# A gated delta rule over 64 steps: loop bodies against one written-out block, the weight split in one or two parts, and the identity of a correction added by VectorE or by TensorE

### What is the reference?

```python
def _L0_attn_a_ref(hidden_states, W_qkvz, W_ba, conv_weight, A_log, dt_bias, norm_weight, W_out):
    qkvz = (hidden_states @ W_qkvz).reshape(Bb, Ss, NUM_K, 2 * DK + 2 * RATIO * DV)
    ...
    mixed = jax.nn.silu(jnp.transpose(conv, (0, 2, 1)))
    ...
    q = _l2norm(q) * DK ** (-0.5)
    k = _l2norm(k)
    g = -jnp.exp(A_log) * jax.nn.softplus(a + dt_bias)
    beta = jax.nn.sigmoid(b)
    def step(state, inp):
        qt, kt, vt, gt, bt = inp
        state = state * jnp.exp(gt)[..., None, None]
        pred = jnp.einsum('bhk,bhkv->bhv', kt, state)
        delta = (vt - pred) * bt[..., None]
        state = state + kt[..., None] * delta[..., None, :]
        out = jnp.einsum('bhk,bhkv->bhv', qt, state)
        return (state, out)
    ...
    core = core * jax.lax.rsqrt(var + EPS) * norm_weight * jax.nn.silu(z)
    return core.reshape(Bb, Ss, VAL_DIM) @ W_out
```

### What does the change do?

The loop and its blocks become one block in which all 64 steps are written out, with no clear and no barrier between them; the semaphores count through. The split of a head's weight becomes items W0 (columns 0 to 511, for q, k and v, split one step early) and W1 (columns 512 to 767, for z) in the orders of ScalarE and GpSimd, and z waits for its own part. TensorE adds the correction's identity to the sum in PSUM with one more matmul for each half, and ScalarE copies the result out, where VectorE added and copied. The orders of all four engines are rearranged, and some items are taken by halves or by single taps. Semaphores with consecutive numbers are cleared by one instruction, in every phase.

```diff
-    for s in sems:
-        nc.gpsimd.sem_clear(s)
+    nums = sorted(set(s.num for s in sems))
+    while nums:
+        n = 1
+        while n < len(nums) and nums[n] == nums[0] + n:
+            n += 1
+        nc.gpsimd.sem_clear(range(nums[0], nums[0] + n))
+        nums = nums[n:]
...
+    part = lambda half: slice(4 * P, WCOLS) if half else slice(0, 4 * P)
+
+    def split_hi(act, half):
+        nc.scalar.activation(wh[:, :, part(half)], wr[:, :, part(half)], ACT.Copy).then_inc(M["w_hi"].handle, 1)
+
+    def split_lo(pool, h, half):
+        M["w_hi"].wait(pool, h, half + 1)
+        nc.gpsimd.tensor_tensor(wl[:, :, part(half)], wr[:, :, part(half)], wh[:, :, part(half)].bitcast(F32), ALU.subtract
+                                ).then_inc(M["w_lo"].handle, 1)
...
-                M["w_hi"].wait(pe, s.weights, 1)
-                M["w_lo"].wait(pe, s.weights, 1)
+                M["w_hi"].wait(pe, s.head, 1)
+                M["w_lo"].wait(pe, s.head, 1)
...
         elif name in ("z0", "z1"):
             h = int(name[1])
+            M["w_hi"].wait(pe, s.head, 2)
+            M["w_lo"].wait(pe, s.head, 2)
...
                 nc.tensor.matmul(b3(xbank[h]), core.nident_h, tt[:, hs(h), :], start=True, stop=False)
+                nc.tensor.matmul(b3(xbank[h]), core.ident_h, tile_of(core.ident_h, HU), start=False, stop=False)
...
+        elif name == "F":
+            for h in halves:
+                M["p_mm"].wait(act, s.k, F_AT + h + 1)
+                M["u_mm"].wait(act, s.k - 1, N_AT + h + 1)
+                nc.scalar.activation(pm[:, hs(h), :], b3(xbank[h]), ACT.Copy).then_inc(M["f_ready"].handle, 1)
...
+        elif name in ("W0", "W1"):
+            half = int(name[1])
+            h = s.head if half else s.head + 1
+            if s.c == (0 if half else CHUNKS - 1) and 0 < h < NUM_K:
+                act.wait_ge(w_loaded, 16 * (h + 1))
+                M["pm_mm"].wait(act, s.k - half, USE["z1" if half else "v1"] + 1)
+                split_hi(act, half)
...
-        elif name == "F":
-            for h in halves:
-                M["p_mm"].wait(dve, s.k, F_AT + h + 1)
-                nc.vector.tensor_tensor(pm[:, hs(h), :], b3(xbank[h]), tile_of(core.ident, HU), ALU.add
-                                        ).then_inc(M["p_ready"].handle, 1)
...
+        elif name in ("W0", "W1"):
+            half = int(name[1])
+            h = s.head if half else s.head + 1
+            if s.c == (0 if half else CHUNKS - 1) and 0 < h < NUM_K:
+                M["pm_mm"].wait(pool, s.k - half, USE["z1" if half else "v1"] + 1)
+                split_lo(pool, h, half)
...
     ORDER = {engine: [item.split() for item in order.replace("\n", " ").split("|")] for engine, order in dict(
-        tensor="""c ks|p q|c qs.0|i D|i KK|p k|p v0|p v1|c qs.1|c dl.0|i E|c dl.1|i P0|c o.0|i T0|c o.1|i P1|
-            p sum|i T1|c s.0|i P2|c s.1|i T2|p z0|i P3|p kt|i T3|c gt.0|i P4|c gt.1|i T4|c out.0|i P5|i TR0|
-            c out.1|i T5|p z1|p kc|i TR1|i F|p vt0|p vt1|i N""",
-        vector="""c ks|c qs.0|p qc|i KK|i B|p kc_|c qs.1|p qg|c dl.0|i S|p kg|c dl.1|i V0|i P0|c o.0|c o.1|i V1|i P1|
-            p v0c|p sum|i V2|i P2|c s|i V3|i P3|c ga|i V4|i P4|p v0g|p v1c|i P5|p z0|p kt|p v1g|p z1|i F|c out""",
-        scalar="""p q|p q0|i D|p k|p k0|p qt|p kt_|p sqq|p v0|p v00|p sqk|i T0|c osq.0|i T1|p v1|c osq.1|i T2|
-            p v10|i T3|p v0t|c gt|i T4|p z0|p v1t|i TR0|i T5|p z1|i TR1|p kc|p vt0|p vt1|i N""",
-        gpsimd="""p q|i D0|p k|i BH.0|p v0|i BH.1|i BL.0|c ss|c d2.0|i BL.1|c d2.1|i PT.0|c ro.0|p v1|c ro.1|i PT.1|
-            p sum""").items()}
-
-    def slots(engine, stage, runs, extra, order):
-        for slot, run in enumerate(runs):
-            extra(engine, slot)
+        tensor="""c ks.0|p q|c ks.1|i D|c qs.0|i KK|c qs.1|p k|p v0|p v1|i E|c dl.0|i P0|c dl.1|i T0|c o.0|i P1|c o.1|
+            p sum|i T1|c s|i P2|p z0|i T2|i P3|p kt|i T3|c gt.0|i P4|c gt.1|i T4|c out.0|i P5|i TR0|c out.1|
+            i T5|p z1|p kc|i TR1|i F|p vt0|p vt1|i N""",
+        vector="""c ks|p qc|i KK.0|c qs.0|i KK.1|i B.0|c qs.1|i B.1|p kc_|i S|p qg|i V0|i P0|c dl|p kg|i V1|c o.0|
+            p v0c.1|i P1|c o.1|p v0c.2|c s.0|i V2|i P2|p v0c.3|p sum|c s.1|c ga.0|i V3|i P3|c ga.1|i V4|i P4|
+            p v0g|p v1c|i P5|p z0|p kt|p v1g|c out.0|p z1|c out.1""",
+        scalar="""p q|p q0|i D.0|p W1|i D.1|p k|p k0|p qt|p kt_|p sqq|p v0|p v00|i T0|p sqk|p v1|c osq.0|p W0|i T1|
+            p v10|c osq.1|p v0t|i T2|i T3|c gt|i T4|p z0|i TR0|i T5|p v1t|p z1|i TR1|i F.0|p kc|i F.1|p vt0|
+            p vt1|i N""",
+        gpsimd="""p q|i D0.0|p k|i D0.1|c ss.0|p W1|i BH|p v0|p v1|c ss.1|c d2.0|i BL|c d2.1|i PT.0|c ro|p W0|p sum|
+            i PT.1""").items()}
+
+    def slots(engine, stage, extra, order):
+        for t in range(STEPS + 2):
+            extra(engine, t)
+            run = {strand: Step(t - back) for strand, back in (("p", 0), ("i", 1), ("c", 2)) if 0 <= t - back < STEPS}
             for strand, name in order:
                 if strand in run:
-                    name, _, half = name.partition(".")
-                    stage(engine, name, run[strand], (int(half),) if half else range(HALVES))
-
-    def block_of(runs, i, first=False, last=False):
-
-        split_at = (0,) if first else (2, 6)
-        splits = split_at[:1] if last else split_at
-
-        with nc.Block() as block:
-            @block.sync
-            def _(sp):
-                if first:
-                    sp.dma_start(wr[:, :, :], w_in[0, :, :, :]).then_inc(w_loaded, 16)
-                    sp.dma_start(nwt[:, :], nw_in).then_inc(nw_loaded, 16)
-                    sp.dma_start(wor[:, :, :], wout_in[0, :, :, :]).then_inc(wo_loaded, 16)
-                    M["w_hi"].wait(sp, 0)
-                    M["w_lo"].wait(sp, 0)
-                    sp.dma_start(wr[:, :, :], w_in[1, :, :, :]).then_inc(w_loaded, 16)
-                    sp.wait_ge(nw_loaded, 16)
-                    sp.wait_ge(wo_loaded, 16)
-                    sp.wait_ge(w_loaded, 32)
-                    return
-                one = lambda src, at: src[at, :, :, :] if isinstance(at, int) else \
-                    src[bass.ds(at, 1), :, :, :].rearrange("a p k n -> p (a k) n")
-                sp.dma_start(wor[:, :, :], one(wout_in, 2 * i + 1)).then_inc(wo_loaded, 16)
-                if not last:
-                    M["w_hi"].wait(sp, 0)
-                    M["w_lo"].wait(sp, 0)
-                    sp.dma_start(wr[:, :, :], one(w_in, 2 * i + 2)).then_inc(w_loaded, 16)
-                    M["wo_ready"].wait(sp, 0)
-                    sp.dma_start(wor[:, :, :], one(wout_in, 2 * i + 2)).then_inc(wo_loaded, 16)
-                    M["w_hi"].wait(sp, 1)
-                    M["w_lo"].wait(sp, 1)
-                    sp.dma_start(wr[:, :, :], one(w_in, 2 * i + 3)).then_inc(w_loaded, 16)
-                    sp.wait_ge(w_loaded, 32)
-                sp.wait_ge(wo_loaded, 16 if last else 32)
-
-            def scale_wo(act, par, load):
-
-                act.wait_ge(wo_loaded, 16 * (load + 1))
-                if load == 1:
-                    M["out_mm"].wait(act, CHUNKS - 1)
-                nc.scalar.activation(wo[:, par, :, :], wor[:, :, :], ACT.Copy, scale=nwt[:, 0:1]
+                    name, _, part = name.partition(".")
+                    stage(engine, name, run[strand], (int(part),) if part else range(HALVES))
...
+    with nc.Block() as block:
+        @block.sync
+        def _(sp):
+            sp.dma_start(wr[:, :, :], w_in[0, :, :, :]).then_inc(w_loaded, 16)
+            sp.dma_start(nwt[:, :], nw_in).then_inc(nw_loaded, 16)
+            sp.dma_start(wor[:, :, :], wout_in[0, :, :, :]).then_inc(wo_loaded, 16)
+            for h in range(1, NUM_K):
+                M["w_hi"].wait(sp, h - 1)
+                M["w_lo"].wait(sp, h - 1)
+                sp.dma_start(wr[:, :, :], w_in[h, :, :, :]).then_inc(w_loaded, 16)
+                M["wo_ready"].wait(sp, h - 1)
+                sp.dma_start(wor[:, :, :], wout_in[h, :, :, :]).then_inc(wo_loaded, 16)
+            sp.wait_ge(nw_loaded, 16)
+            sp.wait_ge(wo_loaded, 16 * NUM_K)
+            sp.wait_ge(w_loaded, 16 * NUM_K)
...
+            def row(pool, h):
+                for m in ("ga_ready", "d2_ready", "qs_ready", "d1_ready", "r_ready", "s_scaled"):
+                    M[m].wait(pool, CHUNKS * (h - 1) - 1)
+                nc.gpsimd.tensor_copy(tabk[:, h % 2, :], tab[:, h, :]).then_inc(M["fact_ready"].handle, 1)
+
+            def extra(pool, t):
+                if t == 0:
+                    row(pool, 0)
+                    nc.gpsimd.memset(tt[:, :, :], 0.0).then_inc(M["zeroed"].handle, 1)
+                    nc.gpsimd.memset(ut[:, :, :], 0.0).then_inc(M["zeroed"].handle, 1)
+                    split_lo(pool, 0, 0)
+                    split_lo(pool, 0, 1)
+                    M["zeroed"].wait(pool, 0)
+                if t and head_at(t, 1) > 0:
+                    row(pool, head_at(t, 1))
...
```

(116 more changed lines are left out.)

50 lines of the change are left out of this document (removed).

### What did one profiled run look like?

One profiled execution on the slowest core, in us unless ns is written; L12 is line 12 of the kernel. 1 busy time (PEld: TensorE's weight loads), 2 busy tenths in 40 slices (PEclk: granted clock), 3 DMA queues, 4 the chain that ended last, 5 costly groups with the idle time before them and its releaser, 6 DMA issues. The chain is left out here.

```text
span 5107.6 us, 115745 instructions
## 1 busy us (share of the span) xinstructions
PE 4345.9 (85%) x46054; PEld 3512.6 (69%) x46054; DVE 3308.5 (65%) x6041; ACT 1936.2 (38%) x4093; POOL 1883.2 (37%) x2065
## 2 busy tenths in 40 slices
PE   4788888888888888888888888689998688699998
PEld 4677677677677677677677677577787344477777
DVE  3777777777777777777777778454555455354454
ACT  2444444444444444444444444222222233122222
POOL 1343444344354343444434434233332211133332
PEclk8888898888888888888888889699999789599999
DMA  1000000000000000000000000000000000000000
GB/s 37 4 10 8 4 10 8 4 10 8 4 10 8 4 10 8 4 10 8 4 10 2 10 2 2 30 17 26 26 15 17 1 1 1 30 27 16 27 15 17
DMA packets 20856, 59.67 MB, mean 12 GB/s; under 512 B 4176, under 2 KB 11216, under 8 KB 18128
## 3 DMA queue, kind: packets, MB, share of 16 engines
q1 hardware_dynamic: 20304, 52.09, 3.0%
HBM read 49.98 MB, written 2.10 MB: 10 GB/s over the span
## 5 line engine op out<-in xcount | busy, mean ns | idle before, releaser
L812 DVE SCALAR_TENSOR_TENSOR d_cv<-d_raw,d_tabk,d_cv 128x512 f32<-128x512 f32 x768 | 689.6, 898 | 85.8 <-ACT d_cv L720 67.7
L995 POOL TENSOR_TENSOR d_bh<-d_gm,cf 128x512 f16<-128x512 f32 x128 | 194.5, 1519 | 1117.2 <-DVE d_gm L861 1117.2
L1520 POOL TENSOR_TENSOR f_eil<-f_ea,f_eih 128x512 fp32r<-128x512 f32 x256 | 330.1, 1291 | 711.0 <-ACT f_eih L1489 711.0
L1580 DVE SCALAR_TENSOR_TENSOR f_ea<-f_eth,f_bank 128x512 f32<-128x512 f32 x256 | 176.2, 688 | 468.8 <-ACT f_eth L1503 468.8
L1503 ACT ACTIVATE f_eth<-f_bank 128x512 f32<-128x512 f32 x256 | 153.0, 598 | 794.5 <-PE f_bank L222 794.5
L222 PE MATMUL f_bank<-f_xh,f_guh 128*128 128x512 f32 x1024 | 415.4, 406 | 33.5 <-PEq L112 19.9
L222 PE MATMUL f_bank<-f_xl,f_guh 128*128 128x512 f32 x1024 | 407.0, 397 | 0.0
L222 PE MATMUL f_bank<-f_xh,f_gul 128*128 128x512 f32 x1024 | 403.9, 394 | 0.0
L222 PE MATMUL a_bank<-a_xh,a_wh 128*128 128x512 f32 x512 | 234.2, 457 | 140.6 <-issue 116.2
L1535 PE MATMUL f_bank<-f_dph,f_eih 128*128 128x256 f32 x1024 | 331.6, 324 | 13.7 <-POOL f_eil L1520 13.7
L710 ACT ACTIVATE d_raw<-a_bank 128x512 f32<-128x512 f32 x256 | 151.8, 593 | 425.0 <-PE a_bank L222 423.9
(11 more groups left out here) (305 smaller groups left out, 12321.3 us busy)
## 6 DMA issues: line engine op xcount, KB each, us to landing
f_gur<-in_gu SPq DMA_DIRECT2D x16, 1024.0 KB, 4.9
a_wr<-in_w SPq DMA_DIRECT2D x16, 768.0 KB, 4.2
f_dpr<-in_dp SPq DMA_DIRECT2D x16, 512.0 KB, 5.7
a_wor<-in_wout SPq DMA_DIRECT2D x16, 256.0 KB, 4.0
x<-in_x SPq DMA_DIRECT2D x1, 2048.0 KB, 8.4
f_sel<-in_sel SPq DMA_DIRECT2D x16, 128.0 KB, 2.1
out_x<-x SPq DMA_DIRECT2D x1, 2048.0 KB, 7.5
b_wr<-in_wqk SPq DMA_DIRECT2D x1, 1024.0 KB, 4.8
```

Source lines behind the costliest of these rows:

```text
L812: m = nc.vector.scalar_tensor_tensor(y, raw[:, blk, :, j:j + P], tap(s.par, blk, j), y, ALU.mult, ALU.add)
L995: nc.gpsimd.tensor_tensor(bh[:, hs(h), :], bn[:, hs(h), :], tile_of(core.ident, HU), ALU.add).then_inc(M["bh_ready"].handle, 1)
L1520: nc.gpsimd.tensor_tensor(il[:, g, :], a3[:, m % 2, :], ih[:, g, :].bitcast(F32), ALU.subtract).then_inc(M["il"].handle, 1)
L1580: nc.vector.scalar_tensor_tensor(a1[:, m % 2, :], th[:, m % 2, :], 1.0, bank[m % 2][:, :], ALU.add, ALU.mult).then_inc(M["a1"].handle, 1)
```

### What were the times without the change?

| | before |
|---|---|
| median of 3 runs | 5111.76 us (5110.31 to 5112.7) |
| the profiled execution's own time | 5109.28 us |
| its span | 5107.6 us |
| mean granted TensorE clock | 0.885 |
| TensorE matmul busy | 4345.9 us (85%) |
| VectorE busy | 3308.5 us (65%) |
| ScalarE busy | 1936.2 us (38%) |
| GpSimd busy | 1883.2 us (37%) |
| instructions | 115745 |

### Faster or slower?

Faster: a run takes 5.7% less time than it did.

The kernel after takes 4814.93 us (median of 4, 4810.89 to 4825.75) against 5111.03 us: a ratio of 0.9427, with an interval of 0.9407 to 0.9446. 296 us are gone, where 242 were forecast. The profiled execution has a span of 4824.0 us against 5107.6.

The account below looks back on a forecast made before the run. TensorE was taken to bound a plain step. From 5111.8 us: less 102 (boundaries), 143 (splits) and 10 (clears), plus 30 (extra matmul), less 16 (orders), about 4870 us; range 4800 to 4930.

Parts of the forecast that it names:

- TensorE bounds a plain step: In a step with no block boundary or weight split, 44.8 us, TensorE is the bound, busy for 41.0 us.
- The new orders: In each of the 64 steps they fill part of TensorE's 3.8 us idle: a quarter microsecond, 16 us saved.
- most waits only move: Most TensorE waits in a plain step belong to the chain between engines and only move; hence only 16 us saved.
- The eight block boundaries: Steps across a block boundary take 12.7 us more than plain ones; writing out removes eight, 102 us saved.
- the clears at the phase ends: At the ends of the phases, clearing ranges instead of single semaphores saves an estimated 10 us.
- The 15 weight splits: Steps beginning with a weight split take 9.5 us more; moved into idle time for 15 of 16 heads, 143 us saved.
- The extra matmul and the copy by ScalarE: In each step's correction, one more 512-column matmul per half costs 0.4 to 0.76 us, about 30 us; ScalarE is no bound.

### Why the number was right and most of its reasons were not

The main cause of the 296 us is the new set of orders, the fixed sequences in which each engine issues its items. Put into the old kernel alone, with nothing else of the change, they took it from 5110 to 4924.61 us, a gain of 186 us; taken out of the new kernel they cost 281 us (5095.97 against 4814.93 us). The 296 us are these 186, 121 for the written-out block, the split in two parts and the range clears beside the new orders (4924.61 to 4803.21 us), less the 12 by which the medians differ once TensorE adds the identity.

The orders act mostly through TensorE's clock. Put into the old kernel alone they shortened its 63 steps behind the first output by 182 us; 142 of these were busy time of TensorE (2610 to 2468 us) with the same matmuls, at a granted clock of 0.93 for 0.88, and 40 were idle time. In a plain step of the old kernel TensorE stood for 2.28 us in the middle, as its next product needed a bank of PSUM that VectorE emptied only behind a convolution of 3.97 us; the clock was still 0.99 over the 5 us around that wait, and then fell to the lower of its two levels, 1.2 GHz: 0.52 over the next 3.5 us, and later in the step once more, 0.62 over 4.5 us. With the new orders TensorE's longest wait in a plain step was 1.35 us, and such a step with the same 580 matmuls kept 1.00 throughout: 41.8 us for 44.8, of which 2.6 us were busy time and 0.4 idle time. From the old kernel to the new one the mean granted clock rose from 0.885 to 0.923, and TensorE's busy time fell by 110 us though it ran 128 matmuls more. The Trainium skill describes this in TensorE: Matmul & The Clock Gate, section "HAM oscillation — how this bites in real kernels": a wait lets the array's clock throttle, and the work behind it starts cold. The traces of this case agree in that the clock falls behind a wait; here it is a wait of 2.28 us for another engine, and the first work behind it still ran at full clock (0.99 from 1015 to 1020 us, with the wait over at 1018.04).

Point by point, of what was forecast:

1. That TensorE bounds a plain step: right. But the step's 41.0 us of TensorE time were taken as fixed, and this is the step of the argument that failed. A granted clock of 0.92 stood in the same row, and at 1.00 the same matmuls took 38.5 us. Busy time of TensorE is not work until it is read beside the clock.
2. The new orders, forecast at 16 us: 186 us alone, and 249 us when put beside the written-out block and the split in two parts (5051.95 to 4803.21 us). That most waits only move was wrong for this engine: where and how long it waits goes with how much of the step runs at 1.2 GHz.
3. The eight block boundaries, forecast at 102 us, and the clears at the phase ends, at 10 us. In the old orders the written-out block with range clears gave 112 us (4999.67 us). That this equals the sum is luck, as it is made up otherwise: 65 us in the 63 steps behind the first output, which hold seven of the boundaries, 11 us before that output, where the eighth lies, and 35 us in the three later layers, whose stretch fell from 1852 to 1817 us. A boundary was priced too high, at 12.7 us over a step of 44.8: four steps in a row across one took 201.3 us in the old kernel and four others 191.1, which is 10.2 less; with the boundaries gone, four steps again took 191.1 us, though unevenly (47.4 and 41.4 us for plain steps, at clocks of 0.86 and 0.96). The clears were priced too low: cleared by range, with all else as before, the kernel took 5060.15 us, 51 us less, 25 of them outside the 63 steps where 10 were forecast, and the step across a boundary kept 9 us of its 12.7.
4. The 15 weight splits, forecast at 143 us: this term fell altogether. In the new kernel the split put back in one part cost 26 us (4840.71 us). In the old orders the split in two parts even lost 52 us (4999.67 to 5051.95 us). The step with the split became shorter, by 3.4 us, and another one longer by 7.0, at a clock of 0.82 in place of 0.96 with the same 564 matmuls. In that other step the clock falls behind the same wait of 2.28 us in both kernels; with the split in one part it was back at full speed within 4 us, with the split in two parts it stayed at 0.50 for over 10 us. Why it stayed is open.
5. The extra matmul and the copy by ScalarE, forecast to cost 30 us: with the identity back on VectorE the new kernel took 4803.21 us, 12 us less, inside the uncertainty of the two ratios. So in the new orders a cost is not shown, and one of 30 us is not ruled out. In the old orders the same move cost 44 us (5051.95 to 5095.97 us).

The forecast of 4870 us was 55 us too high, inside its range, and that it came so close is luck: terms that were too large (boundaries, splits and clears, 255 us, of which 58 were there beside the old orders and 121 beside the new ones) and one far too small (the orders, 16 us for 186) nearly cancelled. The terms do not add: the split in two parts is worth -52 us in one set of orders and +26 us in another.

Either part of the new orders is worse than none. VectorE's new order alone made the old kernel slower by 157 us (5269.03 us), and the new orders of the three others by 382 us (5494.06 us), each with two waits of TensorE in every step, of 2.6 and of 1.7 to 1.8 us, and a clock of 0.83 and 0.80. VectorE's new order already frees the bank that TensorE stood for, so the removal of that one wait is not the gain: with the full set no wait of over 1.7 us on average comes back in every step.

### What carries over to other kernels?

Read the granted clock of TensorE beside its busy time, step by step; in this kernel a step at 0.92 had 2.6 us of 41 to give back without any work removed. Before a pause is priced as the difference of two steps, ask what the steps behind it will look like once it is gone, and whether their waits fall where TensorE is then held at the lower clock. Orders of engines are to be changed together: here one part alone was a loss of 157 us and the rest alone one of 382 us, and the whole a gain of 186 us.

### What was not expected of the hardware?

- An idle stretch of 2.3 us in TensorE cost more after it than in itself. With the orders of before and the identity moved to TensorE and ScalarE, 4 us in which TensorE was busy for 1.22 us were followed by 14 us of unbroken work at a clock of 0.54.
- A kernel settles into a repeating pattern of slow and fast steps, though their matmuls are nearly as many (564 to 586): 47.2, 51.1, 47.8, 48.4 us in one, 46.3, 46.3, 45.7, 42.6 us in the kernel after.
- The same wait has no fixed price. Behind one of 2.28 us, in the same step with the same 564 matmuls, the clock was low for under 4 us in one kernel and for over 10 us in another, and the step took 41.4 and 48.4 us.
- Clears of single semaphores by GpSimd were 3.7 of the 8.6 us at a block boundary, and 9 of the 10.8 us between the first and the second layer (10.83 us before, 1.73 us by range).
